# Keys and queries projected by dimension, two scratch reads issued by ScalarE, and one table of small weights

### Which function is being tuned?

```python
# token attention: one set of weights per patch n (64 patches), batch 64, ATT 192, INF 768
q = einsum('bnf,nfd->bnd', flat, Wq) + bq      # k and v likewise
scores = einsum('bnd,cnd->nbc', q, k) / sqrt(ATT)
attn = einsum('nbc,cnd->bnd', softmax(scores), v)
att = layernorm(attn) * ln_g + ln_b + flat @ p1_w + p1_b
h = softmax(((((att@w0+b0)@w1+b1)@w2+b2)@w3+b3)@w4+b4 + att@p2_w+p2_b)
# fast-weight attention over h (12 heads of 64): M is updated token by token
# M_new = M - coef kn^T, coef = pred + lr (pred - v), pred = M kn, out = M q
# then out @ Wo.T, a gate, and a feed-forward block with its norm
```

### What was edited?

Keys and queries of a pair are computed with dimensions as rows: the weights are the stationary operand, 64 columns at a time, and the patches move. They come out in the layout that the scores need, so the transposes, two copies and a joining product are gone; one bias step of VectorE serves both. Scores now belong to the same pair. The last pair has an order of its own. The read of the first scratch is issued by ScalarE in round 28 for all chunks but the last (there SyncE keeps it in round 26), that of the second in round 36 for the first two chunks. The second scratch is laid out by row, so that its read is contiguous and its write has 64-byte pieces. Eleven loads of small weights become one of a padded table.

```diff
 def load_rest(t):
     if t >= 2:
-        sp.wait_ge(S["own_q_mm"], t - 1)
         sp.wait_ge(S["own_copied"], t - 1)
...
+def load_last():
+    t = PAIRS - 1
+    sp.wait_ge(S["v_mm"], t - 1)
+    load_rest(t)
+    sp.dma_start(w_kv[t % 2][:, :, 0, :, :], d["Wkv"][t][:, :, 0]).then_inc(S[f"kv_in{t % 2}"], 16)
+    sp.dma_start(w_kv[t % 2][:, :, 1, :, :], d["Wkv"][t][:, :, 1]).then_inc(S["chain_in1"], 16)
...
-for dst, src in [(cw[:, 0, :], d["kqvT"][0:P]), ... eleven in all]:
-    sp.dma_start(dst, src).then_inc(S["cw_in"], 16)
+sp.dma_start(weights[:, :], d["weights"]).then_inc(S["cw_in"], 16)
...
-if r == 26:                       # SyncE: read of the first scratch
+if r == 26 and j == LAST:
...
-    sp.dma_start(i_dram.rearrange("h (b c) t -> (h b) c t", c=BLK), inv)
+    sp.dma_start(i_dram.rearrange("(b c) h t -> h b c t", c=BLK), inv)
-if r == 34:
+if r == 34 and j >= BESIDE:
...
-    sp.dma_start(d16, i_dram.rearrange("h r t -> r h t"))
+    sp.dma_start(d16, i_dram)
...
+if r == 28:                       # ScalarE
+    act.wait_ge(S["n_stored"], 16 * (j + 1))
+    act.dma_start(blocks, n_dram.rearrange("h (b c) s -> (h b) c s", c=BLK)).then_inc(S["gather_done"], 16)
+if r == 36 and j < BESIDE:
+    act.wait_ge(S["inv_stored"], 16 * (j + 1))
+    act.dma_start(d16, i_dram).then_inc(S["scatter_done"], 16)
...
+def keys(t, *groups):             # TensorE
+    for g in groups:
+        for k in range(CH):
+            for e in range(2):
+                last = mm(PS[HD * e:HD * e + HD, pair_bank(t), HD * g:HD * g + HD], w_kv[t % 2][:, e, 0, k, HD * g:HD * g + HD],
+                          xt[t % 2][:, k, 64 * e:64 * e + 64], k == 0, k == CH - 1)
+def queries(t):                   # the same with w_q and T32 columns of xt
...
+def values(t, *parts):
+    for k in parts:
+        for e in range(2):
+            last = mm(PS[64 * e:64 * e + 64, 0, 0:ATT], xt[t % 2][:, k, 64 * e:64 * e + 64],
+                      w_kv[t % 2][:, e, 1, k, :], k == 0, k == CH - 1)
...
+for t in range(PAIRS - 1):
+    keys(t, 0, 1)
+    between(t, 0)
+    keys(t, 2)
+    queries(t).then_inc(S["tqk_mm"], 1)
+    turn_probs(t - 1)
+    between(t, 1)
+    values(t, 0, 1, 2)
+    scores(t)
+    values(t, 3, 4, 5)
+    attend(t - 1)
+    between(t, 2)
+    between(t, 3)
+last_step()   # queries, turn_probs, attend(t-1), keys, scores, then values, with the points between
```

More of the change, by code:

```diff
@@ L58 @@
 T32 = 32
[L59 to L63, removed]
+AT_PT, AT_ATTN = 64, 192
+DG = ATT // HD
+QK = DG * (HD + T32)
+AT_SCORES = QK
+PARAMS = (("consts", P, P + 2 * G + 2 + IMAGES), ("vecs", P, 16), ("att_bias", HALF, 4), ("mod_bias", P, 2), ("tok_g", P, ATT),
+          ("gamma", P, ATT), ("beta", P, ATT), ("bo", P, ATT), ("bqk", P, 3 * DG * PAIRS), ("bv", P, CHUNKS * ATT), ("lr", P, HEADS + HH),
           ("same_head", P, P), ("kn_g", P, HD), ("kn_b", P, HD), ("chain_b", P, 3 * HC), ("ffn_b2", HALF, 2))
+WEIGHTS = (("kqv_a", P, ALL), ("kqv_b", P, ALL), ("mod1a", P, 2 * MOD_PAIR), ("mod1b", P, 2 * MOD_PAIR), ("gate_a", P, ATT), ("gate_b", R2 + 1, ATT),
+           ("wo", P, HH * ATT), ("ffn1a", P, INNER), ("ffn1b", P, INNER), ("p1_w", P, CH * ATT))
 FOLDS = (("p2a", HALF, ATT), ("p2b", HALF + 1, ATT), ("b4r", HALF + 1, ATT), ("ffn_w2", HALF, 2 * INNER), ("ffn_wo", HALF, 2 * ATT))
@@ L79 @@
  kv_in0 kv_in1 q_in0 q_in1 x_in0 x_in1 par_in cw_in chain_in0 chain_in1 chain_in2 chain_in3
- kv_mm own_q_mm own_copied kv_copied q_copied tqk_mm qkT_ready scores_mm rmax_ready nmax_ready exp_ready prec_ready probs_ready
+ v_mm own_copied v_copied tqk_mm qkT_ready scores_mm rmax_ready nmax_ready exp_ready prec_ready probs_ready
  pt_mm pt_copied attn_mm powers_set zero_set ones_set
@@ L115, in build @@
         n_dram = nc.dram_tensor("n_scratch", (HEADS, P, BLK), F32, kind="Internal").ap()
-        i_dram = nc.dram_tensor("i_scratch", (HEADS, P, BLK), F32, kind="Internal").ap()
+        i_dram = nc.dram_tensor("i_scratch", (P, HEADS, BLK), F32, kind="Internal").ap()
         params = sb("params", [P, columns_of(PARAMS, "")[0]])
@@ L129, in build @@
         head_ones = cst[:, P + 2 * G:P + 2 * G + 2]
-        image_of_tile = cst[:, P + 2 * G + 2:P + 2 * G + 2 + IMAGES]
-        join_parts = cst[:, P + 2 * G + 2 + IMAGES:]
+        image_of_tile = cst[:, P + 2 * G + 2:]
         vecs = param("vecs")
@@ L138, in build @@
         tok_g, gamma, beta, ffn_bias = [param(n) for n in ("tok_g", "gamma", "beta", "bo")]
-        qk_bias = param("bqk").rearrange("p (a e m) -> p a e m", a=PAIRS, e=2)
+        qk_bias = param("bqk").rearrange("p (a g) -> p a g", a=PAIRS)
         bv_rows = param("bv").rearrange("p (j d) -> p j d", j=CHUNKS)
@@ L144, in build, with weight @@
         powers = sb("powers", [P, 3, HEADS])
-        p1w = sb("p1w", [P, CH, ATT])
+        weights = sb("weights", [P, columns_of(WEIGHTS, "")[0]])
+        def weight(name):
+            at, parts, width = columns_of(WEIGHTS, name)
+            return weights[0:parts, at:at + width]
+        p1w = weight("p1_w").rearrange("p (k d) -> p k d", k=CH)
         weff1 = sb("weff1", [HALF, ATT])
         weff2 = sb("weff2", [HALF + 1, ATT])
[L148 to L151, removed]
+        mod1a, mod1b, gate_a, gate_b, ffn1a, ffn1b = [weight(n) for n in ("mod1a", "mod1b", "gate_a", "gate_b", "ffn1a", "ffn1b")]
+        wo = weight("wo").rearrange("p (i d) -> p i d", i=HH)
         ffn2 = sb("ffn2", [INNER, ATT])
-        cw = sb("cw", [P, 2, ALL])
+        cw = weights[:, 0:2 * ALL].rearrange("p (k d) -> p k d", k=2)
         w_kv = [sb(f"w_kv{i}", [P, 2, 2, CH, ATT]) for i in range(2)]
@@ L159, in build @@
         x_own = sb("x_own", [P, CH, P])
-        kv = [sb(f"kv{i}", [P, 2 * ATT]) for i in range(2)]
-        q = sb("q", [P, ATT])
-        pair_kT, pair_qT = sb("pair_kT", [HALF, 2, P]), sb("pair_qT", [HALF, 2, 2 * T32])
+        v = [sb(f"v{i}", [P, ATT]) for i in range(2)]
+        pair_qk = sb("pair_qk", [P, QK])
         rmax, nmax, prob_sum, prob_rec = [sb(n, [2 * T32, 1]) for n in ("rmax", "nmax", "prob_sum", "prob_rec")]
@@ L296, in load_kv @@
                 if t >= 2:
-                    sp.wait_ge(S["kv_mm"], t - 1)
+                    sp.wait_ge(S["v_mm"], t - 1)
                     settled(sp)
@@ L347, in chunk @@
                     settled(sp)
-                    sp.dma_start(i_dram.rearrange("h (b c) t -> (h b) c t", c=BLK), inv).then_inc(S["inv_stored"], 16)
-                if r == 34:
+                    sp.dma_start(i_dram.rearrange("(b c) h t -> h b c t", c=BLK), inv).then_inc(S["inv_stored"], 16)
+                if r == 34 and j >= BESIDE:
                     sp.wait_ge(S["inv_stored"], 16 * (j + 1))
                     settled(sp)
-                    sp.dma_start(d16, i_dram.rearrange("h r t -> r h t")).then_inc(S["scatter_done"], 16)
+                    sp.dma_start(d16, i_dram).then_inc(S["scatter_done"], 16)
                 if r == 52:
@@ L359, in _ @@
                 for point in range(POINTS):
-                    streams = point == 2 and 5 <= t + 2 < PAIRS
+                    streams = point == 2 and 5 <= t + 2 < PAIRS - 1
+                    if point == 2 and t + 2 == PAIRS - 1:
+                        load_last()
                     if streams:
@@ L391, in keep_busy @@
                     mm(PS[:, bank, 0:P], ident, ident)
[L395 to L425, removed]
@@ L427, in scores, with pair_bank @@
-            def scores(a):
[L428 to L436, removed]
+            def pair_bank(t):
+                return 1 + t % 2
@@ new lines, in keys @@
+            def keys(t, *groups):
+                if groups[0] == 0:
+                    pe.wait_ge(S[f"kv_in{t % 2}"], (t // 2 + 1) * 16)
+                    need(pe, "exp_ready", 2 * (t - 1))
+                for g in groups:
[3 more added lines that the diff above has]
+                                      xt[t % 2][:, k, 64 * e:64 * e + 64], k == 0, k == CH - 1)
+                return last
@@ new lines, in queries @@
+            def queries(t):
+                pe.wait_ge(S[f"q_in{t % 2}"], (t // 2 + 1) * 16)
+                need(pe, "exp_ready", 2 * (t - 1))
+                for g in range(DG):
+                    at = DG * HD + T32 * g
+                    for k in range(CH):
+                        for e in range(2):
+                            last = mm(PS[HD * e:HD * e + HD, pair_bank(t), at:at + T32], w_q[t % 2][:, e, k, HD * g:HD * g + HD],
+                                      xt[t % 2][:, k, 64 * e:64 * e + T32], k == 0, k == CH - 1)
+                return last
@@ new lines, in values @@
+            def values(t, *parts):
+                if parts[0] == 0:
+                    need(pe, "v_copied", t)
+                for k in parts:
+                    for e in range(2):
+                        last = mm(PS[64 * e:64 * e + 64, 0, 0:ATT], xt[t % 2][:, k, 64 * e:64 * e + 64],
+                                  w_kv[t % 2][:, e, 1, k, :], k == 0, k == CH - 1)
+                if parts[-1] == CH - 1:
```

(113 more changed lines are left out.)

### What did one profiled run look like?

The page is one execution under the profiler, slowest core; times in us unless marked ns, Lnnn a source line. Parts: engine busy times, 40 slices in busy tenths (PEclk is TensorE's granted clock), DMA queues, the critical chain, the costliest instruction groups (busy, mean ns, idle before and its releaser), DMA issues.

```text
span 531.6 us, 9879 instructions; the slowest of 8 cores (515.1 to 531.6 us)
## 1 busy us (share of the span) xinstructions
PE 424.4 (80%) x3988; PEld 256.4 (48%) x3988; DVE 210.1 (40%) x544; ACT 130.3 (25%) x359; POOL 83.5 (16%) x151
## 2 busy tenths in 40 slices
PE   0662999938896978978786999988459999988885
PEld 0221679734553434434343645545236545665573
DVE  0010120111688312535522257564122575677743
ACT  0000110101111243312120832212108322243622
POOL 0000000000300112304010034040000340415302
PEclk9966899987988989989796999999869999998898
DMA  8999999999997999999999889999967899001100
GB/s 247 324 346 332 340 337 329 219 350 331 327 309 272 341 343 321 305 337 287 326 328 337 277 305 321 334 308 336 307 254 264 258 324 365 11 1 17 25 9 16
DMA packets 30130, 142.48 MB, mean 268 GB/s; under 512 B 14420, under 2 KB 16405, under 8 KB 21141
## 3 DMA queue, kind: packets, MB, share of 16 engines
q1 hardware_dynamic: 30086, 141.85, 80.7%
HBM read 140.67 MB, written 1.18 MB: 267 GB/s over the span
## 4 chain that ended last, share of the span: by engine, by line
PE 42%; DMA 31%; DVE 10%; SPq 8%; issue 3%; POOL 2%; ACT 2%; POOLq 0%; DVEq 0%; ACTq 0%
PE PS L383 37%; DMA xt<-in_x 22%; SPq L333 6%; DMA i_scratch<-region 4%; PE PS L386 4%; DMA region<-n_scratch 3%; SPq L299 2%; POOL region L1164 2%; DMA n_scratch<-region 2%; PE PS L759 1%; DVE region L1457 1%; ACT probs L1049 1%; DVE region L1477 1%; DVE region L1471 1%; DVE cw_sum L1356 1%
## 5 line engine op out<-in xcount | busy, mean ns | idle before, releaser
L383 PE MATMUL PS<-w_kv,xt 128*64 128x384 f32 x768 | 160.9, 546 | 77.9 <-DMA xt<-in_x 77.9
L383 PEld LDWEIGHTS PS<-w_kv,xt 128*64 128x64 f32 x768 | 50.8, 148 | 135.9 <-DMA xt<-in_x 80.0
L383 PE MATMUL PS<-region 64*64 64x64 f32 (+6 forms) x1208 | 78.6, 275 | 1.5 <-DVE region L1657 0.5
L383 PEld LDWEIGHTS PS<-region 64*64 64x64 f32 (+4 forms) x1208 | 68.9, 148 | 6.7 <-issue 4.1
L1049 ACT ACTIVATE probs<-PS,nmax 32x64 f32<-32x64 f32 x64 | 19.5, 305 | 213.5 <-DVE nmax L1703 212.7
L1693 DVE TENSOR_TENSOR pair_kT<-PS,params 96x256 f32<-96x256 f32 x32 | 13.4, 419 | 118.2 <-PE PS L383 118.2
L1164 POOL TENSOR_TENSOR region<-region,powers 128x12 f32<-128x12 f32 (+4 forms) x31 | 46.5, 1500 | 65.0 <-DVE region L1537 53.2
L1235 POOL COPY x_own<-xt 128x48 f32<-128x48 f32 x64 | 13.5, 264 | 216.5 <-DMA xt<-in_x 158.6
L383 PE MATMUL PS<-w_q,xt 128*32 128x192 f32 x768 | 44.5, 335 | 0.0
L383 PE MATMUL PS<-cw,region 128*128 128x512 f32 (+5 forms) x96 | 37.9, 519 | 0.9 <-ACT region L1087 0.9
L383 PEld LDWEIGHTS PS<-w_q,xt 128*32 128x32 f32 x768 | 18.7, 109 | 24.0 <-issue 19.7
(11 more groups left out here) (246 smaller groups left out, 495.0 us busy)
## 6 DMA issues: line engine op xcount, KB each, us to landing
w_kv<-in_Wkv SPq DMA_DIRECT2D x32, 2304.0 KB, 13.8
w_q<-in_Wq SPq DMA_DIRECT2D x32, 1152.0 KB, 16.3
xt<-in_x SPq DMA_DIRECT2D x32, 384.0 KB, 13.0
region<-in_w SPq DMA_DIRECT2D x3, 2304.0 KB, 39.6
params<-in_params SPq DMA_DIRECT2D x1, 1217.0 KB, 19.2
cw<-in_kqvT SPq DMA_DIRECT2D x1, 1158.0 KB
region<-in_folds SPq DMA_DIRECT2D x1, 608.0 KB, 19.4
region<-in_w0T SPq DMA_DIRECT2D x1, 579.0 KB, 31.2
```

The lines of the kernel that those rows point to most:

```text
L383: return nc.tensor.matmul(dst, lhsT, rhs, start=first, stop=last)
```

### How long did it take before?

| | before |
|---|---|
| median of 3 runs | 533.7 us (529.78 to 557.99) |
| profiled execution: time / span of the slowest core | 533.71 / 531.6 us |
| spans of the eight cores | 515.1 to 531.6 us |
| TensorE (PE) busy | 424.4 us, 80% |
| VectorE (DVE) busy | 210.1 us, 40% |
| ScalarE (ACT) busy | 130.3 us, 25% |
| DMA | 142.48 MB, mean 268 GB/s |

### What happened to the run time?

Slower: a run takes 2.6% more time than it did.

| | before | changed |
|---|---|---|
| median | 532.74 us | 545.25 us |
| ratio of changed to before | | 1.026, 95% interval 1.018 to 1.034 |
| spans of the eight cores | 515.1 to 531.6 us | 529.6 to 543.2 us |
| instructions | 9,879 | 17,290 |
| TensorE busy, slowest core | 424.4 us | 451.6 us |

The kernel became slower. In a second set of runs, where the kernel before took 538.36 us, the changed kernel again took 1.017 (1.010 to 1.025) of the time before.

What follows compares the result with a forecast made beforehand. Bound by the weight stream from 105 to about 450 us, then by a chain of dependent steps. 533.7 - 9 (store waits) - 4 (one table) - 6 (tail), with 0 for the projection, gave 514.7 us; predicted 515, range 502 to 529.

Steps and rivals of the forecast that it cites:

- Transfers: Weight stream: less blocked issuing and one load for eleven small ones, taken as 9 us and 4 us gained.
- 9 from waits in front of the stores: Weight stream: about 23 us of issuing blocked by scratch stores goes; transfers under way hide part, so 9 us gained.
- 4 from the one table: Eleven small issues become one; 4.7 us lost where they starve the queue, of which 4 us taken as gained.
- TensorE per pair: Projection of each pair: 6.7 to 8.1 us after, 6.42 before; dropped transposes weigh against it, so 0 us.
- The idle 77.9 us: TensorE's total wait for the next pair's weights and patches; absorbs less than half of 179 us in the slower case.
- Tail: Last pair: scores and softmax run while the values' weights land; transposes, copies and bias steps leave the chain; 6 us gained.
- The strongest way to the slower side: Projection: narrow matmuls at 66 ns a record, 12.0 us a pair, about 630 us; slower by over 2% given chance 0.08.

Runs made afterwards that it cites:

- the transfer side alone: Kernel before with scratch reads issued by ScalarE two points later, second scratch laid out by row, eleven small loads as one table, old projection; 526.96 us, 0.978 of before.
- The kernel with 52: Changed kernel with queries summed over half of the 768 inputs, 18 matmuls a pair in place of 36; 535.97 us, 0.995 of the kernel before.
- those with 49: Changed kernel with a pair's queries as 12 wide matmuls in place of 36: 160 columns, 531.96 us, 0.988 of before; 208 columns, 535.72 us, 0.994.

### Why was the prediction wrong?

The prediction was 515 us, range 502 to 529, faster by over 2% in 7 cases of 10; the kernel takes 545.25 us, 1.026 of before (1.018 to 1.034). **The main cause: keys and queries by dimension nearly double TensorE's instructions (from 2 x 3,988 to 2 x 7,764), and their fetch, in batches of 256 over the DMA engines that also carry the weight stream, stops TensorE in 9 to 13 gaps of up to 3.5 us, 13.5 to 19.6 us on each core.** Each of the 86 gaps on the eight cores ends 1.0 to 1.7 us after a batch of instructions has been carried. With the queries in a third of the matmuls but as busy as in the changed kernel (76.2 and 77.8 us), the ratio fell from 1.017 (1.010 to 1.025) to 0.994 (0.990 to 0.998) on the same chip, and the gaps to 0.9 to 3.9 us.

- *Transfers: 13 us gained (9 from waits in front of the stores, 4 from the one table).* The sum came out near. The reads by ScalarE, the other scratch layout and the one table of small weights, with the old projection, took 0.978 (0.974 to 0.983) of before, 11.7 us less. Which of the three brings it was not parted, so whether the 9 and the 4 us hold singly isn't known, and that their sum fits may be luck. With the new projection beside them the moved reads bring nothing measurable: putting them back to SyncE gave 1.018 (1.011 to 1.026), where the changed kernel has 1.017 and 1.026.
- *TensorE per pair: 6.7 to 8.1 us of projection in place of 6.42, and 0 us put to it.* This is the step that failed. Against the transfer side alone, the new projection with its order of scores costs 4.0 to 4.9%, some 21 to 26 us. Its busy time was within the bounds, 7.76 us a pair; with transposes and scores TensorE works 16.3 us longer over the kernel. The mistake was to put 0 to it and to count engine time alone: the number of instructions, 72 narrow records for keys and for queries in place of 24 wide ones, had no price in the sum. The idle 77.9 us did absorb much (patches were waited for 40.5 us instead), but not where it was needed: between 301 and 408 us of the kernel before the eight cores wait 4.0 to 15.1 us for patches, and those of the changed kernel at most 0.7 us, with 5.1 to 7.8 us of gaps in its place. Time lost there delays the freeing of the next buffer. On core 6 the load of pair 13 is issued at 204.1 us before and 200.3 after, that of pair 24 at 343.1 and 345.3, that of pair 26 at 364.8 and 375.0 us; over the eight cores that of pair 26 comes 0.7 to 13.4 us later.
- *Tail: 6 us gained by scores before values.* It was not gained. From the issue of the last pair's weights to the end of a core it takes 94.0 to 95.9 us before and 93.6 to 101 us after. The last pair's values were issued at 442.96 us on the slowest core and such a transfer lands in 10.9, at about 454 us, while TensorE, which was behind, took up that pair's queries at 461.45 and its keys at 464.70 us. So an order that hides the softmax under a transfer had no transfer to hide it under. With the queries in few wide matmuls the stretch is 92.8 to 98.9 us, still without a clear gain.
- *The strongest way to the slower side: narrow matmuls at 66 ns a record, the pace of the old weight loads, 630 us.* Its direction was right, its mechanism wrong. Keys and queries run at 83.9/2304 = 36 and 77.8/2304 = 34 ns a record. Half the columns cost nearly the same time, so the moving columns don't set the pace of the queries; what does was not tried.

### What carries over to other kernels?

Price a change of stationary and moving operand by its instruction count as well as by its columns: count TensorE's instructions, divide by 256, and ask how many of these fetches fall into a stretch in which a weight stream holds the DMA engines and TensorE has no slack. A gap marked "issue" in the middle of one run of matmuls, at a multiple of some 126 records from the last and just after an instruction packet, is such a fetch. And look where the idle time lies: of 78 us over the span, a fifth of the kernel held only 4 to 15 us.

### What did the runs show of the hardware that was not expected?

- TensorE's instructions come in packets of 16.4 KB on a queue of the same 16 DMA engines: 32, 49, 52 and 61 packets for 2 x 3,988, 6,228, 6,612 and 7,764 matmuls and weight loads, always one per 256.
- TensorE resumes from such a gap 1.0 to 1.7 us after the packet's end, in each of the 86 gaps of the changed kernel.
- The gap cost is not linear in the count: no gap with 32 packets, 0.2 to 4.8 us with 49, 6.0 to 11.6 us with 52, 13.5 to 19.6 us with 61. The kernel with 52 still has its queries in narrow matmuls, those with 49 have them in wide ones; whether the density of instructions counts beside their number was not tried. None shows after the stream's end.
- Matmul records of a 128x64 stationary operand cost 36 ns of busy time with 64 moving columns and 34 ns with 32.
